# ACT instead of SyncE issues the stores of the base rows in a graph-attention and top-k FFN kernel

### Which function is being tuned?

```python
# x: (4, 1024, 1024), ctx_512: (4, 1024, 256)
def per_graph(x, a):                      # a = layernorm(x) used as the adjacency
    h = gat_layer(x, a, W0, a_self0, a_neigh0, b0)
    return gat_layer(h, a, W1, a_self1, a_neigh1, b1)
...
x = x + xattn(ctx_512, layernorm(x), ...)
n = layernorm(x)
# ffn(n): logits = n @ Wr + br; top 128 rows of each graph
#         h = gelu(fx @ W1 + b1); out_l = h @ W2 + b2       (1024 -> 4096 -> 1024)
#         n with softmax(weights) * out_l added at the chosen rows
x = x + ffn(n, ...)
```

### Which lines change?

The function that waits for one base tile and issues its store gets a new name, and in the layers ACT calls it: after the four copies of a slot it asks for the four stores. SyncE's calls in the slots 5 and 7 are gone. The stores of graph 3, beside the FFN, stay with SyncE. The last hunk is in a fallback program that these inputs don't run.

```diff
-    def sp_base(e, b, t):
+    def store_base(e, b, t):
         e.wait_ge(s.base_made, b * NT + t + 1)
         e.dma_start(out[bass.ds((b * NT + t) * P, P), :], x1_of(b)[:, t]).then_inc(s.base_out[t // (NT // 2)], 16)
-    s.sp_base = sp_base
+    s.store_base = store_base
...
                     if S == 6:
                         sp_rows(e, b, 2)
-                    if b and S - 1 in BASE_AT:
-                        for t in BASE_AT[S - 1]:
-                            s.sp_base(e, b - 1, t)
...
                 if p == EARLY - 1:
                     for t in range(NT):
-                        s.sp_base(e, B - 1, t)
+                        s.store_base(e, B - 1, t)
...
                     if b and S in BASE_AT:
                         for t in BASE_AT[S]:
                             s.act_base(e, b - 1, t)
+                        for t in BASE_AT[S]:
+                            s.store_base(e, b - 1, t)
...
                     for t in range(NT):
-                        s.sp_base(e, b, t)
+                        s.store_base(e, b, t)
```

### Where does the old version spend its time?

How to read it: one execution, slowest core, us unless ns; L and a number is a source line. 1 busy time by engine, 2 the same in 40 slices (tenths; PEclk the granted TensorE clock), 3 DMA queues, 4 the chain that set the end, 5 groups by cost and what they waited for, 6 DMA issues and landing times.

```text
span 909.2 us, 9861 instructions
## 1 busy us (share of the span) xinstructions
PE 713.1 (78%) x3428; PEld 603.3 (66%) x3428; DVE 550.0 (60%) x1080; ACT 340.9 (37%) x566; POOL 156.7 (17%) x139
## 2 busy tenths in 40 slices
PE   0054897995788977894537799999898999999992
PEld 0044776874667766783536687978686878788992
DVE  8757685659774587564815996644444433345671
ACT  4615344444451245233305336426041323141570
POOL 0316161353122710050025000110000000001000
PEclk9999898988788888897666899999999999999997
DMA  8912183292336915496559918654041323243640
GB/s 262 319 61 99 46 287 129 77 229 103 131 135 233 219 35 231 175 235 241 229 187 304 268 48 300 197 176 141 25 139 47 94 92 106 79 123 110 211 160 27
DMA packets 94088, 143.39 MB, mean 158 GB/s; under 512 B 7634, under 2 KB 67154, under 8 KB 94036
## 3 DMA queue, kind: packets, MB, share of 16 engines
q1 hardware_dynamic: 84308, 115.44, 37.6%
q0 software_dynamic: 9728, 27.30, 13.0%
HBM read 115.42 MB, written 27.30 MB: 157 GB/s over the span
## 4 chain that ended last, share of the span: by engine, by line
PE 57%; DVE 23%; DMA 8%; ACT 4%; issue 3%; POOL 1%; SPq 1%; ACTq 0%; DVEq 0%
PE ps L728 19%; PE ps L710 17%; PE ps L969 11%; PE ps L920 4%; DMA fw<-in_L_ffn_W_dram 3%; DVE diag L324 2%; DVE bn L250 2%; DVE ps L252 2%; DVE top_at L1008 2%; DMA cs<-in_ctx_dram 2%; DVE top L1007 2%; PE ps L305 1%; ACT exp L933 1%; DVE hT_lo L950 1%; PE ps L1136 1%
## 5 line engine op out<-in xcount | busy, mean ns | idle before, releaser
L728 PE MATMUL ps<-fxT_hi,fw_hi 128*128 128x512 f32 (+2 forms) x352 | 123.1, 350 | 6.0 <-DVE fw_lo L561 3.9
L728 PE MATMUL ps<-fxT_hi,fw_lo 128*128 128x512 f32 (+2 forms) x352 | 122.5, 348 | 0.0
L728 PE MATMUL ps<-fxT_lo,fw_hi 128*128 128x512 f32 (+2 forms) x352 | 122.2, 347 | 0.0
L710 PE MATMUL ps<-fw_hi,hid_hi 128*128 128x512 f32 x256 | 104.7, 409 | 9.1 <-DVE fx L634 5.0
L969 PE MATMUL ps<-w_hi,hT_hi 128*128 128x512 f32 x256 | 109.0, 426 | 0.0
L969 PE MATMUL ps<-w_lo,hT_hi 128*128 128x512 f32 x256 | 106.8, 417 | 0.0
L969 PE MATMUL ps<-w_hi,hT_lo 128*128 128x512 f32 x256 | 106.0, 414 | 0.0
L710 PE MATMUL ps<-fw_lo,hid_hi 128*128 128x512 f32 x256 | 103.4, 404 | 0.0
L710 PE MATMUL ps<-fw_hi,hid_lo 128*128 128x512 f32 x256 | 103.2, 403 | 0.0
L674 ACT ACTIVATE fw_hi<-fw 128x1024 fp32r<-128x1024 f32 x44 | 46.2, 1049 | 137.2 <-PE ps L710 137.1
L561 DVE TENSOR_TENSOR fw_lo<-fw,fw_hi 128x1024 fp32r<-128x1024 f32 x44 | 52.9, 1221 | 50.7 <-ACT fw_hi L652 50.7
(11 more groups left out here) (222 smaller groups left out, 1353.8 us busy)
## 6 DMA issues: line engine op xcount, KB each, us to landing
fw<-in_L_ffn_W_dram SPq DMA_DIRECT2D x88, 512.0 KB, 4.7
xa<-in_x_dram SPq DMA_DIRECT2D x32, 512.0 KB, 5.7
x<-in_x_dram SPq DMA_DIRECT2D x6, 2048.0 KB, 12.0
out_dram<-x SPq DMA_DIRECT2D x24, 512.0 KB, 3.9
layer_rows<-y SPq DMA_DIRECT2D x16, 512.0 KB, 3.1
x<-in_L_xattn_W_dram SPq DMA_DIRECT2D x8, 512.0 KB, 7.7
cs<-in_ctx_dram SPq DMA_DIRECT2D x16, 256.0 KB, 4.7
x_last<-in_x_dram SPq DMA_DIRECT2D x2, 2048.0 KB, 11.1
```

The costliest lines, as they stand in the source:

```text
L710: ins = e.matmul(ps[:, 2 + r % 2], hids[w][:, j, b * P:(b + 1) * P], w2s[x][:, j, h * HALF:(h + 1) * HALF], start=(j == 0 and n == 0), sto ...
L728: ins = e.matmul(ps[:, j % 2, at], w1s[w][:, j % 2, kk], fxT[x][:, kk, at], start=(kk == 0 and i == 0), stop=(kk == KD - 1 and i == 2))
```

### How fast was the old version?

| what | value |
|---|---|
| time, median of 3 | 908.07 us (905.55 to 908.52) |
| the profiled execution | 911.0 us, span 909.2 us, mean granted clock 0.905 |
| PE busy | 713.1 us (78%) |
| DVE busy | 550.0 us (60%) |
| ACT busy | 340.9 us (37%) |
| chain that ended last | PE 57%, DVE 23%, DMA 8%, ACT 4%, issue 3% |
| `out_dram<-x` stores | 24 of 512 KB, issued by SyncE, between 243.9 and 445.2 us |
| base copies of ACT, L292 | 24 of 1,227 ns in the layers, four at a time |

### Faster or slower?

Run time went up by 0.77%.

The kernel after takes 915.57 us (median of 8, 913.04 to 919.62) against 908.37 us for the kernel before on the same chip (median of 8, 905.55 to 910.75). The ratio is 1.0077, 95% interval 1.0058 to 1.0096: 7.0 us slower, 5.3 to 8.7.

What follows compares the result with a forecast made beforehand. No engine is full in the layers; a chain of waits hops between PE, DVE, ACT and transfers. 4.6 + 4 = 8.6 us, less 1.5 for slack: 908.1 + 7.1, about 915 us, between 908.5 and 921.

Steps and rivals of the forecast that it cites:

- ACT's term: Slot 4 of graphs 1 and 2: ACT's issues exceed its spare time, each slips about 2.3 us, 4.6 us together.
- The collision: Slot 4 of graph 3: stores leave near 419, beside the x_last loads and the cs load; 4 us, an estimate.
- 1.5 us off for slack: Taken off the sum of 8.6 us for slack further on in the chain.
- 6.9 us as the most: Slot 4 of graph 3: upper bound for another 2.1 MB of stores beside the loads.
- 306 GB/s: Slot 4 of graph 3: rate from 4.4 MB of x_last and cs loads moving from 414.85 to 429.40.
- The price of an issue: ACT's issuing per group of four stores: 2.5 to 3.2 us, six groups, about 18 us in all.
- The three groups of slot 6: ACT's issues there are absorbed by about 4 us of idle time before its next eviction.
- SyncE's freed issue time: SyncE gains about 20 us, but is late for nothing on the chain because of stores, so no gain.

### Why the prediction came out near the time, and which of its steps were off

I had forecast 915 us, by 4.6 us for ACT's issuing in slot 4 of graphs 1 and 2, 4 us for a collision of stores and loads in graph 3, and 1.5 us off for slack. The time was 915.57 against 908.37 us, a ratio of 1.0077. That the sum came so near was luck: ACT's term was about 3.7 us too large, the collision's was 1.5 us too small, and another 1.5 had been taken off for slack that no trace shows.

**The main cause.** In slot 4 of graph 3, four stores of 512 KB now leave at 414 us, together with two x_last loads of 2 MB, and a load of 256 KB of the context (cs, whose squares go into a bound that the FFN's part of the program checks) asked for behind those loads lands after 18.67 us instead of 13.17. In its fixed order ACT evicts y, a block of layer 1's output, only when it has read cs, and DVE takes the statistics of x only after y, so the whole delay stands on the chain. With this one group of stores moved to ACT and the other five left with SyncE the kernel is 5.1 us slower (ratio 1.0056, 1.0038 to 1.0074), out of 7.0 for all six. When ACT issued all 24 stores but asked for these four only after it had read cs, the loss was 2.6 us and the cs load took 13.23 us. It takes neither ACT nor a second queue: with ACT issuing nothing, and SyncE sending the same four stores between the x_last loads and the cs load, the loss was 5.9 us, as cs was asked for 2.7 us later and took 3.0 us longer. The size fits the bytes: 2.10 MB at the 357 GB/s of that stretch are 5.9 us, and in the change the load was 5.5 us longer. The Trainium skill ("DMA: Bandwidth & Descriptors", Issuing engines are not separate DMA queues) states that the transfers of all issuing engines run on the same 16 DMA engines and interleave, and that a second issuing engine saves only issue time. The traces agree: the rate was 357 GB/s with two queues against 346 with one, and the added bytes cost about their own time.

**The collision: right in mechanism, undersized.** I saw that the stores would leave earlier, into the x_last loads ahead of the cs load, and put 4 us on it, with 6.9 us as the most. It was 5.5 us in the traces. The 4 was a guess inside the bound, and two inputs were off. I had the stores leave at 419 us, after the last copy; they left from 414.07 us on, one by one, with the loads. And I had 306 GB/s for the stretch, because I counted the 4.4 MB of the three loads alone; a y store of 0.5 MB, asked for at 414.42 us, moved in it too, 4.98 MB in all at about 342 GB/s. With 342 to 357 GB/s the most would have been 5.9 to 6.1 us.

**ACT's issues: the step that failed.** I had said that the last of the four copies has to end before the first store may leave, and therefore added four issues, 2.5 to 3.2 us, to ACT's time, of which 2.3 us in each of two slots would reach the chain. The order of the program says four copies, then four stores; but in the trace ACT asked for the first store at 236.72 us, when the first copy had ended and before the third and fourth had begun, and the copies ran on without a gap. The last issue ended 0.66 us after the last copy, and then ACT waited 1.22 us (graph 1) and 1.54 us (graph 2) for a cs load, which took 4.86 and 5.17 us beside the stores against 3.3 and 4.4 before. So by the traces what was left in these two slots was the collision again, in small, and not ACT's issuing. What reached the chain was 0.5 and 0.4 us, by the means of eight traces that scatter by as much, where I had 2.3 each; with these two groups alone moved the ratio was 1.0013 (0.9997 to 1.0030), 1.2 us where I had 4.6. The price of an issue was off as well, though less: I took it from four that SyncE sent at once one behind the other (3.20 us); spaced by the copies they took 0.40, 0.34, 0.52 and 0.62 us. Where ACT sent the four without a copy between them, it did stand still for 2.38 us.

**The three groups of slot 6: none found, as forecast.** I had them absorbed by some 4 us of idle time before the next eviction. Moved alone they gave a ratio of 1.0003 (0.9977 to 1.0028), which leaves room for up to 2.5 us.

**The 1.5 us taken off for slack: not found.** 5.5 and 0.9 us are 6.4 us, within the interval of 5.3 to 8.7. From the y store ahead of slot 4 of graph 3 to the FFN's first weight load it was 49.5 us before and 54.5 after, 5.0 us more, so that nearly all of the collision's 5.5 us arrives at the FFN. No run shows a gain from SyncE's freed issue time, as forecast; but the 20 us that I gave it are too many, as the rows of slot 6 (3.73 us for four) hold waits for copies between issues of 0.33 us.

**What stays open.** With the five groups other than the colliding one on ACT the ratio was 1.0035 (1.0019 to 1.0051), 3.2 us; the slot 6 groups and the other two slot 4 groups moved by themselves sum to 1.5 us. The intervals overlap. In the trace of those five groups the layers, from the y store ahead of slot 4 of graph 1 to the FFN's first weight load, took 226.9 us against 226.1 before, so that only 0.8 us of the 3.2 lie there. Its 12 runs had a mean granted clock of 0.906, the 31 of the kernel before 0.909: part of the rest may be PE's clock, and so may part of the 5.1 us of the colliding group, whose runs had 0.906 too. Why the clock was lower, and whether it came of the change, was not settled.

### What carries over to other kernels?

When a transfer changes its issuer, ask first at what moment it will now leave and what is in flight then: four stores that nobody waited for cost 5 us because they left 16 us earlier, in front of a small load on which two in-order engines stood. Copies and the stores that wait for them, both on one engine, overlapped here, so that the engine paid only for what stuck out behind the last copy, 0.66 us; price that end and not the number of issues. A late, harmless place in a queue can be worth keeping, and the time of an issue row in the trace doesn't show it; the wait of the load behind it does.

### What did the runs show of the hardware that was not expected?

ACT issued three of four stores under its own activations: copies back to back at 1.13 us from start to start, issues of 0.40, 0.34 and 0.52 us beside them, and no gap in the copies. An issue took longer in a group sent at once than in one spaced by copies: behind the copies of slot 6 of graph 3, four issues of SyncE took 0.33 us each; one behind the other they went from 0.43 up to 1.17 us (3.20 us for the four), and with ACT as issuer, after cs, the last two took 0.79 and 1.30 us (2.13 us for the two). Why is not shown. A row of several issues can hold waits: its time is not their sum. Two queues beside each other lost no rate: 357 GB/s with them, 346 GB/s with one.
